# A two-lane GRU loop: gathered rows transposed unsplit, high and low parts taken in PSUM, rings of four row buffers

**Profiler page.** One profiled execution on the slowest core, in us unless ns is written; L12 is line 12 of the kernel. 1 busy time (PEld: TensorE's weight loads), 2 busy tenths in 40 slices (PEclk: granted clock), 3 DMA queues, 4 the chain that ended last, 5 costly groups with the idle time before them and its releaser, 6 DMA issues.

```text
span 804.3 us, 21600 instructions
## 1 busy us (share of the span) xinstructions
PE 751.0 (93%) x6058; PEld 693.2 (86%) x6058; DVE 646.7 (80%) x2395; ACT 517.8 (64%) x1968; POOL 559.7 (70%) x703
## 2 busy tenths in 40 slices
PE   1179999999999999999999999999999999999998
PEld 0169989998988999889898999899999998999997
DVE  7868878887877888777788888888888887888885
ACT  1137767676766777666666676666676766677774
POOL 6767767776766777667676777677777776777773
PEclk9989999999999999999999999999999999999999
DMA  2673765554585555737848543343357443443333
GB/s 85 80 29 36 30 36 37 37 37 28 36 33 30 37 37 36 32 32 36 36 31 34 37 37 33 31 38 36 34 33 35 38 34 31 37 36 35 32 36 33
DMA packets 31666, 29.54 MB, mean 37 GB/s; under 512 B 11434, under 2 KB 22828, under 8 KB 31660
## 3 DMA queue, kind: packets, MB, share of 16 engines
q0 software_dynamic: 17344, 18.13, 46.6%
q1 hardware_dynamic: 14316, 11.36, 5.3%
HBM read 28.06 MB, written 1.38 MB: 37 GB/s over the span
## 4 chain that ended last, share of the span: by engine, by line
POOL 27%; issue 23%; PE 23%; DMA 20%; POOLq 1%; DVE 1%; ACT 0%; DVEq 0%
POOL x_raw L370 24%; DMA x_raw<-in_L_rec_embedding_dram,item_now 20%; PE RC L473 8%; PE U L473 4%; POOL item_now L366 2%; PE RC L454 2%; PE RC L450 2%; PE RC L452 2%; PE xT L443 2%; PE U L454 1%; PE U L450 1%; PE U L452 1%; POOLq L408 1%; PE U L540 0%; DVE x_split L758 0%
## 5 line engine op out<-in xcount | busy, mean ns | idle before, releaser
L370 POOL DMA_INDIRECT x_raw<-in_L_rec_embedding_dram,item_now x536 | 518.2, 967 | 212.5 <-issue 191.0
L806 DVE TENSOR_TENSOR rh<-r_gate,h 128x128 f32<-128x128 f32 x520 | 155.2, 299 | 89.8 <-ACT r_gate L572 81.5
L473 PE MATMUL RC<-rh,w_h 128*128 128x128 f32 x1040 | 214.7, 288 | 12.5 <-DVE rh L806 12.4
L572 ACT ACTIVATE r_gate<-RC 128x128 f32<-128x128 f32 x521 | 144.6, 278 | 124.7 <-PE RC L473 108.7
L473 PE MATMUL RC<-h,w_h 128*128 128x128 f32 x1042 | 217.8, 291 | 0.1
L473 PE MATMUL U<-h,w_h 128*128 128x128 f32 x1040 | 206.5, 280 | 0.0
L580 ACT ACTIVATE cand<-RC 128x128 f32<-128x128 f32 x520 | 144.5, 278 | 86.3 <-PE RC L473 85.0
L450 PE MATMUL RC<-x_parts,w_x_hi 128*128 128x256 f32 x523 | 191.6, 366 | 1.9 <-DMA bias_rows<-ended_dram 1.5
L830 DVE SCALAR_TENSOR_TENSOR fresh<-u_gate,cand 128x128 f32<-128x128 f32 x521 | 152.5, 293 | 34.1 <-ACT cand L580 26.1
L473 PEld LDWEIGHTS RC<-rh,w_h 128*128 128x128 f32 x1040 | 158.8, 192 | 18.7 <-DVE rh L806 15.5
L835 DVE TENSOR_TENSOR h<-kept,fresh 128x128 f32<-128x128 f32 x521 | 152.4, 293 | 17.1
(11 more groups left out here) (120 smaller groups left out, 618.6 us busy)
## 6 DMA issues: line engine op xcount, KB each, us to landing
x_raw<-in_L_rec_embedding_dram,item_now POOLq DMA_INDIRECT x536
turn_now<-turn_dram SPq DMA_DIRECT2D x66, 128.0 KB
bias_rows<-ended_dram SPq DMA_DIRECT2D x132, 1.0 KB
ranked<-sorted_dram SPq DMA_DIRECT2D x1, 516.0 KB, 3.6
records<-in_r_item_his_dram SPq DMA_DIRECT2D x1, 512.0 KB, 5.1
ended_dram<-ended SPq DMA_DIRECT2D x5, 64.0 KB, 3.3
len_row_i<-in_r_seq_lens_dram SPq DMA_DIRECT2D x1, 256.0 KB, 3.1
turn_dram<-turns SPq DMA_DIRECT2D x2, 128.0 KB, 3.7
```

Source lines behind the costliest of these rows:

```text
L370: pool.indirect_dma_start(x_raw[j][:, c, :], None, embedding[:, :], bass.IndirectOffsetOnAxis(item_now[j][:, c:c + 1], 0)).then_inc(s_x[j] ...
L473: return nc.tensor.matmul(out_cols, w_h[:, w], operand, start=False, stop=True, skip_group_check=True)
L572: nc.scalar.activation(r_gate[lane][:, :], RC[lane][j][:, r_col(step)], ACT.Sigmoid).then_inc(s_r[lane], 1)
L806: nc.vector.tensor_tensor(rh[lane][:, :], r_gate[lane][:, :], h[lane][:, :], ALU.mult).then_inc(s_rh[lane], 1)
```

**Timings so far.**

| | before |
|---|---|
| time, median of 3 runs | 807.02 us (806.97 to 807.07) |
| profiled execution: time, span | 806.05 us, 804.3 us |
| TensorE products busy | 751.0 us (93%) |
| VectorE busy | 646.7 us (80%) |
| ScalarE busy | 517.8 us (64%) |
| GpSimd busy | 559.7 us (70%) |
| row gathers on GpSimd | 536, 967 ns mean |
| loads of end marks, loads of turn rows | 132, 66 |

**Task.**

```python
x = embedding[item_his]
mask = jnp.arange(t)[None, :] < seq_lens[:, None]
def step(h, inp):
    xt, m = inp
    xh = jnp.concatenate([xt, h], axis=-1)
    g = jax.nn.sigmoid(xh @ gate_kernel + gate_bias)
    r, u = jnp.split(g, 2, axis=-1)
    xrh = jnp.concatenate([xt, r * h], axis=-1)
    c = jnp.tanh(xrh @ cand_kernel + cand_bias)
    h_new = u * h + (1.0 - u) * c
    h = jnp.where(m[:, None], h_new, h)
    return (h, None)
hT, _ = lax.scan(step, h0, xs)
```

**Modification.** Loops run over doubles (two quads) after one quad outside them. Rows and item numbers have rings of four buffers in place of two. The rows are transposed as gathered, two steps of 64 columns side by side in each of two transposes per half. The high part is then taken by two copies out of PSUM, each over 64 partitions, and the low part by two subtractions from PSUM, each over 64 partitions. TensorE waits on the low parts of the next half before its first input product. The order of the input side's products and of some of VectorE's operations is changed, and waits on one engine for several things are put on one count.

```diff
-    EARLY = 4 * HALF_STEPS
+    MAX_DOUBLES = (MAX_QUADS - 1 + 1) // 2
+    RING = 4
+    EARLY = RING * HALF_STEPS
...
-        item_now = [sb(f"item_now{j}", [P, 4], I32) for j in range(2)]
-        x_raw = [sb(f"x_raw{j}", [P, 4, D], F32) for j in range(2)]
-        x_split = [sb(f"x_split{j}", [P, 4, 2, D], F32) for j in range(2)]
-        x_parts = [sb(f"x_parts{j}", [P, COLS], F32R) for j in range(2)]
+        item_now = [sb(f"item_now{b}", [P, 4], I32) for b in range(RING)]
+        x_raw = [sb(f"x_raw{b}", [P, 4, D], F32) for b in range(RING)]
+        x_parts = [sb(f"x_parts{j}", [P, LANES, HALF_STEPS, P], F32R) for j in range(2)]
...
-            with pool.Fori(0, n) as q:
-                for j in range(2):
-                    pool.wait_ge(s_lo, 2 * q + j + 3)
-                    gathers(j, 2 * q + j + 4, (q + j + 2) * 64, items, q * QUAD_STEPS + (j + 5) * HALF_STEPS)
-            pool.wait_ge(s_x[1], 64 * n + 128)
-            pool.wait_ge(s_item_now, 2 * n + 5)
+            take_items(0, items, RING * HALF_STEPS)
+            with pool.Fori(0, m) as d:
+                for b in range(RING):
+                    after = (b + 1) % RING
+                    pool.wait_ge(s_raw, 4 * d + b + 1)
+                    pool.sem_inc(s_item_seen, 1)
+                    pool.wait_ge(s_item_now, 4 * d + RING + b + 1)
+                    pool.sem_inc(s_item_seen, 1)
+                    for c in range(3):
+                        gather(b, c)
+                    pool.wait_ge(s_x[after], 64 * d + 64 + 64 * (b // 3))
+                    take_items(after, items, 8 * d + 2 * (RING + 1 + b))
+                    gather(b, 3)
+            for b in range(RING):
+                pool.wait_ge(s_x[b], 64 * m + 64)
+            pool.wait_ge(s_item_now, 4 * m + RING + 1)
...
-            def transposes(j, lane):
-                for c in range(lane * HALF_STEPS, (lane + 1) * HALF_STEPS):
-                    rows = x_split[j][:, c, :, :].rearrange("b t d -> b (t d)")
-                    last = nc.tensor.transpose(xT[j][:, c * P:(c + 1) * P], rows, ident[:, :])
+            m = doubles(pe)
+            def transposes(j, b, landed):
+                pe.wait_ge(s_x[b], landed)
+                for l in range(LANES):
+                    rows = x_raw[b][:, l * HALF_STEPS:(l + 1) * HALF_STEPS, :].rearrange("b s d -> b (s d)")
+                    last = nc.tensor.transpose(xT[j][:, l * P:(l + 1) * P], rows, ident[:, :])
                 return last
...
+            def half(j, s, buffer, x_landed, ended_landed):
+                i = 1 - j
+                x_candidate(j, 1)
+                update(0, 0)
+                candidate(j, 0, 0, s)
+                pe.wait_ge(s_kept[1], s + 1)
+                x_update(j, 1).then_inc(s_xu, 1)
+                reset(j, 0, 1, s)
+                transposes(j, buffer, x_landed).then_inc(s_xT, 2)
+                update(0, 1)
+                pe.wait_ge(s_lo, s + 1)
+                pe.wait_ge(s_end[i], ended_landed)
+                x_reset(i, 1).then_inc(s_raw, 1)
+                reset(j, 1, 0, s + 1)
+                candidate(j, 0, 1, s)
+                x_reset(i, 0)
+                update(1, 0)
+                candidate(j, 1, 0, s + 1)
+                x_candidate(i, 0)
+                reset(j, 1, 1, s + 1)
+                update(1, 1)
+                pe.wait_ge(s_kept[0], s + 2)
+                x_update(i, 0)
+                reset(i, 0, 0, s + 2)
+                candidate(j, 1, 1, s + 1)
...
-            with pe.Fori(0, n) as q:
-                for j in range(2):
-                    i = 1 - j
-                    k = 2 * q + j
-                    s = q * QUAD_STEPS + j * HALF_STEPS
-                    update(0, 0)
-                    x_candidate(j, 1)
-                    candidate(j, 0, 0, s)
-                    pe.wait_ge(s_kept[1], s + 1)
-                    x_update(j, 1).then_inc(s_xu, 1)
-                    reset(j, 0, 1, s)
-                    update(0, 1)
-                    x_wait(i, k + 1, (q + j + 1) * 16)
-                    x_reset(i, 0)
-                    pe.wait_ge(s_lo, k + 3)
-                    transposes(j, 0)
-                    reset(j, 1, 0, s + 1)
-                    candidate(j, 0, 1, s)
-                    update(1, 0)
-                    transposes(j, 1).then_inc(s_xT, 1)
-                    x_reset(i, 1)
-                    candidate(j, 1, 0, s + 1)
-                    x_candidate(i, 0)
-                    reset(j, 1, 1, s + 1)
-                    update(1, 1)
-                    pe.wait_ge(s_kept[0], s + 3)
-                    x_update(i, 0)
-                    reset(i, 0, 0, s + 2)
-                    candidate(j, 1, 1, s + 1)
-            pe.wait_ge(s_h[0], n * QUAD_STEPS + 1)
-            pe.wait_ge(s_parts, LANES * (2 * n + 2))
+            for k in range(2):
+                half(k, k * HALF_STEPS, k + 2, 64, 16 * ((k + 1) // 2) + 16)
+            with pe.Fori(0, m) as d:
+                for i in range(RING):
+                    half(i % 2, 8 * d + 2 * i + 4, i, 64 * d + 128, 32 * d + 16 * ((i + 3) // 2) + 16)
+            steps = 8 * m + 4
...
-            def high_part(j, k, landed, transposed):
-                act.wait_ge(s_x[j], landed)
-                act.wait_ge(s_xT, transposed)
-                nc.scalar.copy(x_split[j][:, :, 0, :].bitcast(F32R), x_raw[j][:, :, :]).then_inc(s_hi, 1)
-            def operand(j, lane, k):
-                act.wait_ge(s_xT, k + 1)
-                nc.scalar.copy(x_parts[j][:, pair(lane)], xT[j][:, pair(lane)]).then_inc(s_parts, 1)
+            def high_part(j, step):
+                rows = step_rows(step)
+                return nc.scalar.copy(x_parts[j][rows, :, step, :],
+                                      xT[j][rows, 0:LANES * P].rearrange("p (l b) -> p l b", l=LANES))
             def reset(j, step, lane, s):
...
+            def half(j, s):
+                update(0, 0, s)
+                candidate(j, 0, 0, s)
+                reset(j, 0, 1, s)
+                act.wait_ge(s_xT, s + 1)
+                high_part(j, 0).then_inc(s_hi[0], 2)
+                update(0, 1, s)
+                reset(j, 1, 0, s + 1)
+                candidate(j, 0, 1, s)
+                high_part(j, 1).then_inc(s_hi[1], 2)
+                update(1, 0, s + 1)
+                candidate(j, 1, 0, s + 1)
+                reset(j, 1, 1, s + 1)
+                update(1, 1, s + 1)
+                reset(1 - j, 0, 0, s + 2)
+                candidate(j, 1, 1, s + 1)
             reset(0, 0, 0, 0)
-            with act.Fori(0, n) as q:
-                for j in range(2):
-                    i = 1 - j
-                    k = 2 * q + j
-                    s = q * QUAD_STEPS + j * HALF_STEPS
-                    update(0, 0, s)
-                    candidate(j, 0, 0, s)
-                    high_part(i, k + 3, (q + j + 2) * 64, k + 2)
-                    reset(j, 0, 1, s)
-                    update(0, 1, s)
-                    reset(j, 1, 0, s + 1)
-                    candidate(j, 0, 1, s)
-                    update(1, 0, s + 1)
-                    operand(j, 0, k + 2)
-                    candidate(j, 1, 0, s + 1)
-                    operand(j, 1, k + 2)
-                    reset(j, 1, 1, s + 1)
-                    update(1, 1, s + 1)
-                    reset(i, 0, 0, s + 2)
-                    candidate(j, 1, 1, s + 1)
...
-            nc.vector.tensor_scalar(counts[:, 1:1 + LANES], least[:, :], -1.0, None, ALU.add)
-            nc.vector.tensor_copy(counts[:, 0:1], most[:, :]).then_inc(s_counts, 1)
+            link(nc.vector.tensor_scalar(doubles_i[:, 0:1], most[:, :], 2.0, None, ALU.max))
+            link(nc.vector.tensor_scalar(doubles_i[:, 1:1 + LANES], least[:, :], -2.0, 0.0, ALU.add, ALU.max))
+            nc.vector.tensor_scalar(counts[:, :], doubles_i[:, :], 1, None, ALU.logical_shift_right).then_inc(s_counts, 1)
...
-            def low_part(j, k):
-                dve.wait_ge(s_hi, k + 1)
-                nc.vector.tensor_tensor(x_split[j][:, :, 1, :], x_raw[j][:, :, :], x_split[j][:, :, 0, :],
-                                        ALU.subtract).then_inc(s_lo, 1)
+            def low_part(j, step):
+                rows = step_rows(step)
+                whole = xT[j][rows, 0:LANES * P].rearrange("p (l b) -> p l b", l=LANES)
+                return nc.vector.tensor_tensor(x_parts[j][step_rows(1 - step), :, step, :], whole,
+                                               x_parts[j][rows, :, step, :].bitcast(F32), ALU.subtract)
...
-            def quad(q, turning, last_of_1=False):
-                for j in range(2):
-                    for step in range(HALF_STEPS):
-                        s = q * QUAD_STEPS + j * HALF_STEPS + step
-                        begins = j == 0 and step == 0
-                        ends = j == 1 and step == HALF_STEPS - 1
-                        reset(0, s)
-                        if ends:
```

(181 more changed lines are left out.)

77 lines of the change are left out of this document (32 added, 45 removed).

**Forecast.** The prediction took TensorE's queue to bound the steady stages. A half at 5.55 instead of about 5.75 us, 130 times 0.2, gave 26 us, less 3 us for late turning masks: 784 us, 770 to 803 us in 8 of 10 cases.

**Outcome.** Change in run time: +0.24%.

| | before | after |
|---|---|---|
| time, median of 16 runs | 806.80 us (805.33 to 809.75) | 808.63 us (807.68 to 809.85) |
| ratio to the kernel before | | 1.0024 (95%: 1.0015 to 1.0033) |
| profiled execution, span | 804.3 us | 806.7 us |

784 us was forecast, and the kernel became 0.24% slower. From the page of the kernel after: the busy time of each engine, then the groups of the transposes' successors on ScalarE and VectorE (busy, mean ns, idle before).

What follows compares the result with a forecast made beforehand.

Steps and rivals of the forecast that it cites:

- turning masks: In the late stage, masks that load VectorE were to take 3 us off the 26 us gain.
- TensorE as the limit: In the steady stages TensorE, busy 99.28 of 100 us late, sets the pace; two fewer transposes per half free 27 us.
- The chain's floor: A lane's step of 2.69 us between reset products has almost no slack, so a half can't go much below 5.3 us.
- The extra VectorE pass: Two low parts over 64 partitions, each as long as the single 416 ns one, take VectorE from 84.21 to about 95 of 100.
- the bad case: VectorE's extra 0.4 us delays the lanes' steps; 0.35 us exposed per half against 0.2 saved gives about 825 us; slower: 0.14.
- The gathers: Four row buffers let gathers land two halves ahead, shrinking TensorE's idle two to three per cent in the earlier stage: some 5 us.
- The count of 65 quads: The number of halves stays 130: 65 quads before, and one quad plus 32 doubles is 65 again.

**Why the prediction was wrong.**

A half is two steps of both lanes, a clean half is one in which VectorE has no masked copy; masked copies serve the columns that change from their long to their short user, and lie mostly in the last 69 of the 130 halves.

**The main cause of the measured outcome**, a kernel slower by 0.24% and not faster, is that the change made lane 0's update gate of each half's second step late, and so took away the slack in which VectorE's masked copies had been free. TensorE issues that gate's product behind an input side of three products, and ScalarE takes its sigmoid behind a high-part copy. The sigmoid then starts 2.53 us into the half instead of 2.06 us, VectorE's keep (u*h) 2.84 us instead of 2.68 us, and the blend of lane 0, at 3.11 us where a half has no copy, follows with nothing free between them. A half with two copies rose from 5.65 to 6.06 us, one with one copy from 5.65 to 5.81 us: over 16 and some 34 such halves 6.7 + 5.5 = 12 us. With the gate's product and sigmoid moved forward again and nothing else changed, the kernel took 798.58 us, 0.9907 of the kernel before, where the changed kernel is at 1.0024 (808.63 us): the late gate cost 9.4 us by these ratios. With the same gate made late in the kernel before, that one rose to 815.97 us (1.0119). The prediction had nothing on the order of the gates; it put turning masks at 3 us, as load on VectorE. Which of the two moves, TensorE's or ScalarE's, would do alone was not tried. Nor does the gate explain all that the copies cost: with it early, halves with two copies took 5.73 us against 5.64 before, and those whose one copy opens the quad 5.79 us against 5.65. The change moved VectorE's operations around the copies too, and no run changed those alone.

The late gate is under half of the distance from the forecast of 784 us to 808.63 us. The rest is the gain that did not come.

**TensorE as the limit: the step that failed first.** The prediction read "busy 99.28 of 100 us" as a full queue and turned two fewer transposes into 27 us of that queue, 26 us of them (130 halves times 0.2 us) into gain. A clean first half of a quad went from 5.548 to 5.567 us. With half of the transposes left out of the kernel before and nothing else, it went to 5.480 us and the kernel to 803.78 us (0.9984, interval up to 1.0002): 0.068 us of 0.21 us, or 9 us over 130 halves at most, of which 1.8 us showed (805.61 us beside it). Two things stood in the way. The first was the chain of lane 0 through TensorE, ScalarE and VectorE, as read from the timelines. The second pair of transposes had stood ahead of lane 0's candidate product; without it that product came 0.15 us sooner, met an operand that wasn't there yet, and took 0.49 us instead of 0.39 us. The second was the gathers into two row buffers: in the first part of the run the chain that ended last ran through them and not through TensorE, the first 60 halves took 350.9 us without those transposes and 350.7 us with them, and ScalarE's waits for gathered rows rose from 17.1 to 23.1 us. What the transposes are worth once there are four row buffers was not measured. The Trainium skill says under "Trainium Kernel Development and Optimization", section "Performance Expectations", that matmul busy time is a bad metric for how close a kernel is to roofline, because matmuls are pipelined. The traces agree: busy was 99.28 of 100 us before and 98.06 after with six per cent fewer products (758 against 809), and weight loads were 92.12 and 87.20.

**The chain's floor: right in kind, mis-sized.** The prediction warned that a step's 2.69 us has almost no slack and put the floor of a half at 5.3 us, though two such steps are already 5.38 us. The runs showed 5.48 us twice: 5.480 us with two transposes left out of the kernel before, 5.488 us with one VectorE pass less in the changed one. By the timelines, what was left out of the sum is the 0.10 us that a product costs more when it has waited, and some 0.2 us for which lane 0's reset product stands in TensorE's queue: with the other pair of transposes ahead of it, it started 0.25 us behind the end of its operand, where one that only waited for its operand started 0.06 us behind. No run took that pair away alone.

**The extra VectorE pass: wrong in size and in mechanism.** The prediction took VectorE's load, 0.4 us more per half, as the thing to fear, with 825 us as the bad case. One more pass of the same size in the kernel before left it at 806.57 us (1.0014, 1.0 us more) and its halves as they were. In the changed kernel the pass costs a clean half 0.079 us, for what stands next to it: with one pass over 128 partitions instead of two over 64, that half was 5.488 us and the kernel 804.97 us (0.9994).

**The gathers: right in kind, read from the traces and not isolated.** The prediction gave four row buffers some 5 us. ScalarE's waits for gathered rows, 17.1 us in total before, are gone, and what clean halves took beyond 5.75 us each, the first two halves of the run left out, fell from 8.7 to 4.3 us in all. No run changed the rings alone. The count of 65 quads was right as well: both kernels have 520 tanh operations.

**The unrolled loop: a gain that the prediction did not name.** In the kernel before every second half ends the loop's body, and a clean one took 5.637 us where the others took 5.548. With loops over two quads only every fourth half does. In the changed kernel with one low pass, clean second halves took 5.591 us where the loop turns and 5.501 us where it doesn't, and behind the turn TensorE's last input product for the candidate started 0.20 us later than elsewhere (4.82 against 4.62 us into the half). In the changed kernel itself the clean second half took 5.575 us, 0.06 us less than before. This too is read from the traces; no run changed the loop alone.

**The sum.** By ratios, late gate +9.4 us, everything else -7.5 us (798.58 against 806.11 us beside it). In the profiled executions the changed kernel begins its loop 2.4 us later, is 8.0 us shorter over the first 60 halves (fewer stalls on gathers, shorter second halves) and 8.2 us longer over the rest; with the gate early that last part took 392.2 us, against 401.5 us with it late and 393.3 us before. The step that failed is 130 halves times 0.2 us for the transposes, for which 0.02 us more in one clean half and 0.06 us less in the next was measured; the second is the copies' cost, put at 3 us, which was 12 us.

**What to carry to other kernels.**

Where three engines pass a recurrence around, a busy share near 100% doesn't show which one sets the pace: take the lengths of many steps, sort them by what differs between them, and follow the starts around one chain. Taking work out of a queue pays only where that work stood in front of a product whose operand was already there. When reordering, check the slack behind every operation that moves, also in the iterations with extra work: here a gate that nobody waited for in a clean half cost 9 us in the others. Sort by the place in the loop's body too: a half that ended it was up to 0.09 us longer, and looked like one that had paid for its copies.

**What the runs showed of the hardware.**

- A TensorE product of 128x128 fp32 (two passes) that has waited for its operand shows 0.49 us in place of 0.39 us, and the next one starts 0.24 us behind it in place of 0.14 us. Its weight load starts together with it (both at 612.24 us in the changed kernel), where that of a product that didn't wait starts 0.12 us ahead (610.80 and 610.92 us), under the product in front.
- A VectorE operation over 64 partitions costs as much as one over 128 with the same columns (422 ns against 416 ns), and where it reads from one half of the partitions and writes to the other it didn't overlap its neighbours: in the loop each of 260 started at least 0.31 us behind the operation in front, 0.34 us in the median (0.33 us in the lines above; 0.20 to 0.21 us in the median for 128 partitions), and the next one only at its end. The Trainium skill, "VectorE: DVE Perf Modes", section "Two Vector instructions with no wait between them", states a model by which an instruction is held until the earlier ones have finished when its inputs or output start in another group of 32 partitions than those before. The trace agrees, with 0.33 against 0.21 us.
- With a pass added to the kernel before, VectorE was busy 89.86 us instead of 84.21 of 100, and no kind of half became longer: VectorE's load was not the limit there. That TensorE was busy 99.28 of 100 us didn't make it the limit either: with half of its transposes left out a clean half gave back 0.068 us of 0.21 us.
